# Attention values normalised in their output layout, with sums and inverses passed through DRAM

### What does this kernel compute?

```python
def kernel_func(q, k):
    scores = jnp.einsum('bhqd,bhkd->bhqk', q, k) / jnp.sqrt(jnp.asarray(HD, q.dtype))
    w = jax.nn.relu(scores)
    return w / (jnp.sum(w, axis=-1, keepdims=True) + KERN_EPS)

# attention block, on xn = _layernorm(x)
qkv = (xn @ w_qkv).reshape(Bx, Sx, H, 3 * HD)
q, k, v = jnp.split(qkv, 3, axis=-1)           # each then (B, H, S, HD)
out = jnp.einsum('bhqk,bhkd->bhqd', kernel_func(q, k), v)
out = out.transpose(0, 2, 1, 3).reshape(Bx, Sx, D) @ w_out + b_out
y = xn + out
att = (y - mean(y)) * rsqrt(var(y) + LN_EPS) * gamma + beta
x = x + att

# feed-forward block, on z = _layernorm(x)
real = z @ cos(theta + theta_noise)
imag = z @ sin(phi + phi_noise)
x = x + sqrt(real * real + imag * imag)
```

### What does the change do?

The values are no longer transposed before they are normalised, but for the last group of the last pass. Each group's `pv_sb` is stored to DRAM as it is. At the start of the next pass SyncE loads from there the sums, 64 to a partition, and the raw values as a 128x512 tile in the layout of `oT`; VectorE adds the small constant and takes the reciprocals at hook (0, 7); these go to DRAM (32 KB) and come back broadcast to eight rows a head as `o_scale`; GpSimd multiplies `o_raw` by `o_scale` straight into `oT`. The projection hook moves from (0, 7) to (0, 12), the hooks of VectorE and ScalarE behind it move up to five steps later, and the steps in which ScalarE takes both relus of a pair (`BOTH_LATE`) are rearranged with their number in a pass kept. In the last pass the first three groups take the way through DRAM, with the reciprocals at (3, 7), and the last group is transposed twice as before. `x_beta` is dropped: GpSimd subtracts the mean and adds beta in `x_sb` itself. Semaphore declarations and small context are left out below.

```diff
-BOTH_LATE = ((3, 8, 9, 10, 11, 13, 14), (1, 3, 8, 12, 15), (3, 7, 11, 15), (3, 7, 11, 15))
+BOTH_LATE = ((3, 7, 11, 13, 14, 15), (1, 2, 3, 8, 12, 15), (3, 7, 11, 15), (3, 7, 11, 15))
...
+        sums = sb("sums", [P, H * CW // P])
+        inverse = sb("inverse", [P, H * CW // P])
+        o_raw = sb("o_raw", [P, CW])
+        o_scale = sb("o_scale", [P, CW])
+        pv_dram = nc.dram_tensor("pv_dram", [G, HPG, VW, CW], F32).ap()
+        inverse_dram = nc.dram_tensor("inverse_dram", [H, CW], F32).ap()
...
+                def save_values(c, g):
+
+                    m = G * c + g
+                    sp.wait_ge(pv_out, m + 1)
+                    if g == 0 and c > 0:
+                        sp.wait_ge(raw_loaded, 16 * c)
+                        sp.wait_ge(sums_loaded, 16 * c)
+                    sp.dma_start(pv_dram[g].rearrange("i v q -> (i v) q"), pv_sb[:, :]).then_inc(pv_saved, 16)
+
+                def scale_values(c, groups):
+
+                    heads = HPG * groups
+                    sp.wait_ge(pv_saved, 16 * (G * c + groups))
+                    sp.dma_start(sums[0:HD * heads, :], pv_dram[0:groups, :, HD, :].rearrange(
+                        "g i (a b) -> (g i) a b", a=HD)).then_inc(sums_loaded, 16)
+                    if c > 0:
+                        sp.wait_ge(oT_ready, c)
+                    sp.dma_start(o_raw[0:HD * heads, :], pv_dram[0:groups, :, 0:HD, :].rearrange(
+                        "g i d q -> (g i) d q")).then_inc(raw_loaded, 16)
+                    sp.wait_ge(inverse_ready, c + 1)
+                    sp.dma_start(inverse_dram[0:heads].rearrange("h (a b) -> (h a) b", a=HD),
+                                 inverse[0:HD * heads, :]).then_inc(inverse_saved, 16)
+                    sp.wait_ge(inverse_saved, 16 * (c + 1))
+                    sp.dma_start(o_scale[0:HD * heads, :], inverse_dram[0:heads].unsqueeze(1).to_broadcast(
+                        [heads, HD, CW])).then_inc(scale_loaded, 16)
+
                 def next_queries(c, g):
 
...
-                for g in range(G):
-                    next_queries(0, g)
-                for c in range(1, NC - 1):
-                    next_queries(c, 0)
-                    next_queries(c, 1)
-                    store(Part(c - 1))
-                    next_queries(c, 2)
-                    next_queries(c, 3)
-                store(Part(NC - 2))
+                for c in range(NC):
+                    for g in range(G if c < NC - 1 else G - 1):
+                        if c < NC - 1:
+                            next_queries(c, g)
+                        save_values(c, g)
+                        if g == 1 and c > 0:
+                            store(Part(c - 1))
+                    scale_values(c, G if c < NC - 1 else G - 1)
                 store(Part(NC - 1, 0))
...
+                nc.gpsimd.memset(o_sb[:, :, 0:(G - 1) * HPG * HD], 0.0).then_inc(o_zero, 1)
...
+                def scale_o(c, groups):
+
+                    rows = slice(0, HPG * HD * groups)
+                    pool.wait_ge(raw_loaded, 16 * (c + 1))
+                    pool.wait_ge(scale_loaded, 16 * (c + 1))
+                    if c > 0:
+                        pool.wait_ge(proj_done, c)
+                    nc.gpsimd.tensor_tensor(oT[rows, :], o_raw[rows, :], o_scale[rows, :],
+                                            ALU.mult).then_inc(oT_ready if groups == G else oT_three, 1)
 
...
+                scale_o(0, G)
                 finish(Part(0))
                 for c in range(1, NC - 1):
+                    scale_o(c, G)
                     pool.wait_ge(x2_ready, c)
                     pool.wait_ge(stored, 16 * c)
                     finish(Part(c))
+                scale_o(NC - 1, G - 1)
                 pool.wait_ge(x2_ready, NC - 1)
...
                 def take_pv(m, bank):
 
                     act.wait_ge(pv_done, m + 1)
-                    if m > 0:
-                        act.wait_ge(pvT_done, m)
+                    act.wait_ge(pv_saved, 16 * m)
                     nc.scalar.copy(pv_sb[:, :], bank[:, :]).then_inc(pv_out, 1)
 
...
                 def take_oT(part):
-                    act.wait_ge(oT_done, part.n + 1)
-                    nc.scalar.copy(oT[:, part.cols()], part.o_bank[:, 0:part.tiles * P]).then_inc(oT_ready, 1)
+                    last = slice((G - 1) * HPG * HD, P)
+                    act.wait_ge(oT_done, part.half + 1)
+                    nc.scalar.copy(oT[last, part.cols()],
+                                   part.o_bank[last, 0:part.tiles * P]).then_inc(oT_ready, 1)
 
                 def post_root(part):
...
                 def after_pass(j):
                     part = Part(j)
-                    return [((0, 6), lambda: take_oT(part)), ((0, 12), lambda: post_root(part)),
-                            ((1, 5), lambda: take_x1T(part)),
+                    return [((1, 0), lambda: post_root(part)), ((1, 5), lambda: take_x1T(part)),
                             ((1, 7), lambda: square(part, 0)), ((1, 9), lambda: square(part, 1)),
...
                 act.wait_ge(pv_done, G * NC)
-                act.wait_ge(pvT_done, G * NC - 1)
+                act.wait_ge(pv_saved, 16 * (G * NC - 1))
                 for part in halves:
                     nc.scalar.copy(pv_sb[:, part.cols()], pv[1][:, part.cols()]).then_inc(pv_out, 1)
...
                         nc.vector.tensor_scalar(w_buf[:, s % W_STEPS, 3, :], late[:, 1, :],
                                                 0.0, None, ALU.max).then_inc(relu[1], 1)
 
-                def normalise(m, bank, g, tiles=slice(0, TPC), c=None):
-
-                    own = Own(dve, norm_own, NORM_SEQ * m)
+                def normalise(half, bank, tiles):
+
+                    own = Own(dve, norm_own, NORM_SEQ * half)
                     n = tiles.stop - tiles.start
                     pvT = bank[:, 0:n * P].rearrange("p (t i v) -> p t i v", t=n, i=HPG)
-                    dve.wait_ge(pvT_done, m + 1)
+                    dve.wait_ge(pvT_done, half + 1)
                     own(nc.vector.tensor_scalar_add(den[:, tiles, :], pvT[:, :, :, HD], DEN_EPS))
                     own(nc.vector.reciprocal(den[:, tiles, :], den[:, tiles, :]))
-                    if g == 0 and c:
-                        dve.wait_ge(oT_done, c)
                     nc.vector.tensor_tensor(
-                        o_sb[:, tiles, 32 * g:32 * g + 32].rearrange("p t (i d) -> p t i d", i=HPG),
+                        o_sb[:, tiles, (G - 1) * HPG * HD:].rearrange("p t (i d) -> p t i d", i=HPG),
                         pvT[:, :, :, 0:HD], den[:, tiles, :].unsqueeze(3).to_broadcast([P, n, HPG, HD]),
                         ALU.mult).then_inc(normed, 1)
+
+                def invert_sums(c, groups):
+
+                    rows = slice(0, HPG * HD * groups)
+                    own = Own(dve, inverse_own, c)
+                    dve.wait_ge(sums_loaded, 16 * (c + 1))
+                    if c > 0:
+                        dve.wait_ge(inverse_saved, 16 * c)
+                    own(nc.vector.tensor_scalar_add(sums[rows, :], sums[rows, :], DEN_EPS))
+                    nc.vector.reciprocal(inverse[rows, :], sums[rows, :]).then_inc(inverse_ready, 1)
 
                 def trig_angles(own):
...
                 def after_pass(j):
                     part = start_chain(Part(j))
-                    return [((0, 8), lambda: residual(part)), ((0, 9), lambda: post_stats(part, y)),
-                            ((0, 10), lambda: post_inverse(part, 0)), ((0, 11), lambda: times_gamma(part)),
-                            ((0, 13), lambda: first_residual(part)), ((0, 14), lambda: post_stats(part, x1)),
-                            ((1, 1), lambda: post_inverse(part, 1)),
+                    return [((0, 7), lambda: invert_sums(j, G)),
+                            ((0, 13), lambda: residual(part)), ((0, 14), lambda: post_stats(part, y)),
+                            ((0, 15), lambda: post_inverse(part, 0)), ((1, 0), lambda: times_gamma(part)),
+                            ((1, 1), lambda: first_residual(part)), ((1, 2), lambda: post_stats(part, x1)),
+                            ((1, 3), lambda: post_inverse(part, 1)),
 
                             ((3, 0), lambda: dve.wait_ge(x2_ready, part.n + 1))]
 
...
                         for k in range(NT):
                             relu_step(c, NT * g + k)
-                            if k == 3 and not c == g == 0:
-                                normalise(G * c + g - 1, pv[(g + 1) % 2], (g - 1) % G, c=c)
                             for at, hook in hooks:
                                 if at == (g, k):
                                     hook()
                 dve.wait_ge(xb_ready, 2 * NC)
                 dve.wait_ge(consts_loaded, 64)
                 for c in range(1, NC):
-                    run_pass(c, after_pass(c - 1))
+                    run_pass(c, after_pass(c - 1)
```

(49 more changed lines are left out.)

### What did one profiled run look like?

The page is one execution under the profiler, slowest core; times in us unless marked ns, Lnnn a source line. Parts: engine busy times, 40 slices in busy tenths (PEclk is TensorE's granted clock), DMA queues, the critical chain, the costliest instruction groups (busy, mean ns, idle before and its releaser), DMA issues.

```text
span 438.0 us, 9143 instructions
## 1 busy us (share of the span) xinstructions
PE 427.1 (98%) x3366; PEld 131.3 (30%) x3366; DVE 338.2 (77%) x693; ACT 342.5 (78%) x598; POOL 40.4 (9%) x52
## 2 busy tenths in 40 slices
PE   8899999999999999999999999999999999999985
PEld 6332222222223232222223232222223232222244
DVE  6775788778687967877777967878787977877757
ACT  2767888788787878888888878888887878888843
POOL 4793000000000001000000001000000001000001
PEclk9999999999999999999999999999999999999999
DMA  5027821000010000101010000101010000000000
GB/s 162 25 52 154 168 63 25 1 19 7 1 26 0 25 1 3 49 0 25 1 26 1 25 1 1 49 0 26 1 26 1 0 1 1 25 0 3 1 1 25
DMA packets 6810, 11.27 MB, mean 26 GB/s; under 512 B 1648, under 2 KB 3312, under 8 KB 6384
## 3 DMA queue, kind: packets, MB, share of 16 engines
q1 hardware_dynamic: 6624, 10.56, 10.0%
q10 hardware_dynamic: 144, 0.13, 0.1%
HBM read 1.77 MB, written 1.05 MB: 6 GB/s over the span
## 4 chain that ended last, share of the span: by engine, by line
PE 92%; DVE 3%; ACT 3%; DMA 1%; POOL 0%; issue 0%; DVEq 0%
PE pv L932 57%; PE sc L899 26%; PE pv L939 3%; PE pv L980 1%; PE pv L831 1%; PE pv L840 1%; DMA x_sb<-x_dram 1%; PE pv L852 1%; PE pv L953 1%; ACT w_buf L482 1%; ACT w_buf L479 1%; DVE stats L586 0%; DVE x L720 0%; PE sc L939 0%; PE sc L980 0%
## 5 line engine op out<-in xcount | busy, mean ns | idle before, releaser
L932 PE MATMUL pv<-w_buf,v_sb 128*32 128x512 f32 x2048 | 272.3, 604 | 0.0
L632 DVE TENSOR_SCALAR w_buf<-sc 128x512 f32<-128x512 f32 x256 | 177.0, 691 | 79.0 <-PE sc L899 68.6
L479 ACT ACTIVATE w_buf<-sc 128x512 f32<-128x512 f32 x256 | 153.2, 598 | 74.8 <-PE sc L899 74.6
L482 ACT ACTIVATE w_buf<-sc 128x512 f32<-128x512 f32 (+1 forms) x256 | 185.1, 723 | 0.0
L899 PE MATMUL sc<-q_rep,k_rep 32*128 32x512 f32 x1024 | 135.0, 494 | 1.7 <-ACT w_buf L479 0.9
L636 DVE TENSOR_SCALAR w_buf<-sc 128x512 f32<-128x512 f32 x179 | 121.8, 680 | 0.8 <-PE sc L899 0.8
L899 PEld LDWEIGHTS sc<-q_rep,k_rep 32*128 32x128 f32 x1024 | 53.0, 181 | 216.4 <-ACT w_buf L479 167.7
L932 PEld LDWEIGHTS pv<-w_buf,v_sb 128*32 128x32 f32 x2048 | 40.4, 108 | 65.2 <-ACT w_buf L482 29.1
L406 POOL TENSOR_TENSOR x<-x,mv 128x512 f32<-128x512 f32 (+1 forms) x5 | 4.4, 885 | 309.6 <-DVE x L720 309.6
L860 PE MATMUL pv<-ident 128*128 128x128 f32 x64 | 9.7, 324 | 1.5 <-POOL ident L352 1.5
L860 PEld LDWEIGHTS pv<-ident 128*128 128x128 f32 x64 | 9.4, 238 | 1.5 <-POOL ident L352 1.5
(11 more groups left out here) (107 smaller groups left out, 153.5 us busy)
## 6 DMA issues: line engine op xcount, KB each, us to landing
q_rep<-q_hi SPq DMA_DIRECT2D x30, 64.0 KB, 2.1
q_rep<-q_lo SPq DMA_DIRECT2D x30, 64.0 KB, 2.1
k_rep<-k_hi SPq DMA_DIRECT2D x6, 256.0 KB, 4.1
k_rep<-k_lo SPq DMA_DIRECT2D x6, 256.0 KB, 5.5
x_sb<-x_dram SPq DMA_DIRECT2D x3, 256.0 KB, 4.0
out_dram<-x SPq DMA_DIRECT2D x3, 256.0 KB, 2.7
k_rep<-k_hi SPq DMA_DIRECT2D x6, 64.0 KB, 2.1
k_rep<-k_lo SPq DMA_DIRECT2D x6, 64.0 KB, 2.1
```

The costliest lines, as they stand in the source:

```text
L479: nc.scalar.activation(w_buf[:, s % W_STEPS, 0, :], early[:, 0, :], ACT.Relu).then_inc(relu[0], 1)
L482: nc.scalar.activation(w_buf[:, s % W_STEPS, 2:2 + n, :], late[:, 0:n, :], ACT.Relu).then_inc(relu[0], 1)
L632: nc.vector.tensor_scalar(w_buf[:, s % W_STEPS, 1, :], early[:, 1, :], 0.0, None, ALU.max).then_inc(relu[1], 2 if both else 1)
L932: last = nc.tensor.matmul(bank[32 * i:32 * i + 32, :], v_sb[:, k, HPG * g + i, :], w_buf[:, s % W_STEPS, i, :], start=(k == 0), stop=(k == ...
```

### How long did it take before?

| What | Before |
|---|---|
| Median of three runs | 439.32 us |
| The profiled execution's own time | 439.75 us |
| Span of the profile | 438.0 us |
| Busy TensorE (PE) | 427.1 us, 98% |
| Busy ScalarE (ACT) | 342.5 us, 78% |
| Busy VectorE (DVE) | 338.2 us, 77% |
| Busy GpSimd (POOL) | 40.4 us, 9% |
| DMA traffic | 11.27 MB, mean 26 GB/s |
| TensorE's share of the chain that ended last | 92% |
| PE L932 (values), L899 (scores), L939 (transposes) on that chain | 57%, 26%, 3% |

### What happened to the run time?

The kernel now needs 1.8% less time.

The changed kernel takes 431.39 us (median, 431.25 to 431.57) against 439.38 us for the kernel before on the same chip: a ratio of 0.9816, 95% interval 0.9804 to 0.9828, 8.0 us less. The profiled execution has a span of 429.6 us against 438.0.

What follows compares the result with a forecast made beforehand. TensorE was taken to bound the kernel in the passes. Savings of 10.6 us less 1.8 and 1.5 us of waits gave 7.3 us, 439.3 to 432.0 us, leaned to 431.0 us; range 427.5 to 435.5 us.

Steps and rivals of the forecast that it cites:

- a group of transposes adds its 0.59 us to it: Between scores and values in the passes: 18 groups of four transposes removed at 0.59 us each, 10.6 us saved.
- The lighter VectorE and the copies saved on ScalarE: VectorE's small normalising operations and three ScalarE copies go; neither engine sets the pace, so nothing was counted.
- The round trip through DRAM: Reciprocals at (0, 7) to projection at (0, 12): TensorE waits 0 to about 1.5 us, taken as 0.6 in three passes, 1.8 us.
- 7.2 us of room: The five steps from the reciprocals at (0, 7) to the projection at (0, 12), in which the transfers must fit.
- Short waits: Around the start of group 1, ScalarE's and VectorE's hooks crowd beside ScalarE's pv copy: 0.5 us a pass, 1.5 us.
- the 7.3 us that were summed: Net saving over the whole kernel: 10.6 us of transposes less 1.8 us and 1.5 us of waits.
- a trip of 8.4 us: The DRAM chain with the slower broadcast load, said to make TensorE wait up to about 1.5 us a pass.
- one of 12 us: Strongest opposing case: DRAM trip 12 us instead of 7, TensorE idle over 4 us a pass, about 442 us; slower 0.08.

### Why was the prediction right, and where its terms were off?

The main cause of the gain is that TensorE, which sets the pace of every step, no longer runs 18 groups of four transposes between scores and values. With only these put back into the changed kernel it took 440.84 us in place of 431.39, about 9.4 us more, though VectorE and ScalarE kept their lighter load.

- **A step (the scores and values for 128 keys) is TensorE alone, and a group of transposes adds its 0.59 us to it.** Right. The steps that had one went from 2.02 to 1.43 us. Removing three tiles of four from the kernel before, and nothing else, brought 5.6 us (439.60 to 433.98), all of it in the steps where they stood.
- **The lighter VectorE and the copies saved on ScalarE are worth nothing by themselves.** Right: with them kept and the transposes put back, the kernel was even 1.3 us slower than the one before.
- **The round trip through DRAM (the inverses of the sums stored, loaded back broadcast, multiplied in) makes TensorE wait 0.6 us a pass, 1.8 us in all.** This step failed: TensorE waits for nothing there. With all the added transfers and their waits left out the kernel took 431.33 us, against 431.39. The prediction summed the trip to 7.1 us, or 8.4 with a slower load, against 7.2 us of room. In the second pass it took 6.9, from VectorE's addition at 132.13 us to the end of GpSimd's multiply at 139.00, with other parts: 0.73 us on VectorE instead of 0.4, 1.46 us for the store of the inverses instead of 2.7, 3.33 us for the broadcast load instead of 2.7 to 4.0. So it fits the room as it was counted, and the room was larger: the projection starts at 139.96, 7.8 us behind the addition, which leaves 0.96 us (0.86 and 1.19 us in the next two passes). The Trainium skill, "DMA: Bandwidth & Descriptors", section "Anatomy of one DMA — SWDGE (gpsimd) path", gives a fixed cost of about 2.0 us plus the bytes by the bandwidth to a transfer that GpSimd issues. The stores here are issued by SyncE: the one of 32 KB was there in 1.4 us from its issue and those of 256 KB in 2.0 us. No run here issues them from GpSimd.
- **Short waits where the hooks (pieces of the pass before, run between steps) of ScalarE and VectorE crowd around the start of group 1, 0.5 us a pass, 1.5 us in all.** Right in place, half of the true size: the steps there grew by 1.06 us a pass, 3.2 us in all. That the net was 0.54 us a pass, 1.6 us, near the forecast, is luck: other steps of group 0, which the moved hooks left, became 0.52 us a pass shorter, for which nothing had been counted. Of the two engines it was VectorE; ScalarE's copy of pv, which the prediction added to the crowd, was not needed for it. With only VectorE's statistics, multiplication by gamma and first residual cut to a quarter and ScalarE's relus as they were, the kernel took 429.10 us, and the steps there fell by 1.1 us a pass, all that the change had added. In the longest of them VectorE's multiplication by gamma (1.13 us) stands in front of its relu, the relu ends late, and the scores wait for the bank.
- **Not foreseen: the transposes of one group were free.** In the first pass ScalarE loads a table (1.28 us) right behind the place where a group of transposes stood. TensorE waits for ScalarE's relu behind that load in any case: a later step took 2.08 us with the transposes and 2.66 without, so 0.58 us of the 10.5 never came. In the changed kernel the load stands from 101.27 to 102.55 us, ScalarE's relu behind it ends at 103.25, and the scores that the code has wait for it start at 103.31. With the transposes put back, and with one of four left in the kernel before, this step again took up what they cost or saved; no run left the load out. The Trainium skill, "ScalarE: Activation LUTs", section "What ACT_TABLE_LOAD costs", gives about 1283 ns for a load; the trace agrees, with 1.28 us.

Against the 7.3 us that were summed, the traces give 10.5 - 0 - 3.2 - 0.6 + 1.6 = 8.3 us for the loop of steps in the profiled executions, and the medians of the whole time differ by 8.0 us. The 1.8 us for the round trip was too much, the waits around group 1 were put 1.7 us too low, and the table load and the shorter steps were not counted. These misses offset each other in part, so that the forecast of 431.0 us came within 0.4 us of 431.39 is in part luck. Two of the sums are off as well: a trip of 8.4 us against 7.2 us of room is a wait of 1.2 us, not 1.5, and one of 12 us would give 4.8 us in each pass, 444.6 us by the prediction's own terms and not 442. Such a trip was far from what happened; by the distance of 0.96 us a trip of over 7.8 us would have begun to cost, which was not tried.

One part of the change that the prediction counted nothing for guards half of the gain: the steps in which ScalarE takes both relus. With the old choice of them the changed kernel took 435.59 us, 4.2 us more. Its trace shows VectorE's relus late behind its own other work; that this alone is the cause was not tested.

### What carries over to other kernels?

Where one engine sets the pace of every step, price what is removed by its length on the chain, then subtract the places where that engine has to wait anyway, a table load or a crowded neighbour, since there the time is only exchanged. The long way round through DRAM was free here because its chain was shorter than the steps up to its reader; read that distance from the trace, to the tenth. When work of a second engine is moved, rebalance what the two engines share (here the relus), and test the engine that a wait names by making one engine lighter alone.

### What did the runs show that was not expected?

- The first of four transposes costs 0.26 us of the chain and each further one 0.11 us by division (0.59 for four, 0.26 for one; two and three were not run): cutting a group to a quarter saves little more than half of it, and only removing it whole brings its 0.59.
- A wait for two engines was put down to the wrong one: ScalarE's relu ended 0.09 us after VectorE's and was named, though TensorE's code did not wait for it; with VectorE lighter the wait was gone while ScalarE's relu ran on past the start of the scores.
- 6.15 MB more of traffic, from 26 to 41 GB/s on average, lengthened no step by more than 0.02 us, the spread between two traces.
